# Keys of a graph layer gathered from one array of node rows and target rows through an index table

## The diff under test

The node stage stores to `rows1_d[0:N]` in place of `out`, and the target rows are in `rows1_d[N:N+E]`, which `x1_d` now names. A table `place_d` holds for each node the row that is valid for it: first its own number, then, put by POOL through `scai`, N plus the number of the target's last edge. POOL then looks up the place of each source (`placei`), and the key stage gathers with it. There are 50 units of 4 puts and 50 of 4 look-ups: 6 units in the block of the target gathers, 4 in that of the statistics, 70 in the node stage, 20 in the target stage. ACT issues 50 copies of 1 MB from `rows1_d` to `out`, 20 in the target stage and 30 in the key stage. Transfers of 125 edge rows are cut in 112 and 13 rows (`move_edges`).

```diff
 NT = E // TP
+HEAD = 112
 ROWE = 2 * TP
...
+def move_edges(eng, to, rows, sema):
+    for part in (slice(0, HEAD), slice(HEAD, TP)):
+        eng.dma_start(to[part], rows[part]).then_inc(sema, 16)
...
 def indexed(chunks, ready, transfers, first=0):
...
     xd_d = nc.dram_tensor("xd_d", (E, D), f32, kind="Internal").ap()
-    x1_d = nc.dram_tensor("x1_d", (E, D), f32, kind="Internal").ap()
+    rows1_d = nc.dram_tensor("rows1_d", (N + E, D), f32, kind="Internal").ap()
+    x1_d = rows1_d[N:N + E, :]
+    place_d = nc.dram_tensor("place_d", (N, 1), i32, kind="Internal").ap()
     s_d = nc.dram_tensor("s_d", (ECH, 128, CE), f32, kind="Internal").ap()
...
         scai = sb("scai", [TP, NT], i32)
+        edgei = sb("edgei", [TP, NT], i32)
+        placei = sb("placei", [TP, NT], i32)
+        id_put, id_get = ([nc.alloc_semaphore(name=f"id_{n}{t}") for t in range(TE)] for n in ("put", "get"))
+        copied = nc.alloc_semaphore(name="copied")
         tailc = sb("tailc", [TP, NT])
...
         v_step, t_done, c_done, rows_st = sem("v_step"), sem("t_done"), sem("c_done"), sem("rows_st")
+        numbered = sem("numbered")
         wraw = [buf[i][:, 0:128] for i in range(4)]
...
         CO, TA, NTA, INV, TCV, ZE, ON = range(7)
+        itself = bufs[0:TP, 4 * 512:4 * 512 + N // TP].bitcast(i32)
         row = store[0:1, PAD + 256 * 20:PAD + 256 * 20 + 512]
...
                 sp.dma_start(stay_d.rearrange("(r e) -> r e", e=ROWE), stay_b).then_inc(rows_st, 16)
+                sp.wait_ge(numbered, 2)
+                sp.dma_start(place_d.rearrange("(p n) o -> p (n o)", p=TP), itself).then_inc(rows_st, 16)
                 for c in range(2, 4):
                     load_nodes(sp, c, c)
-                sp.wait_ge(rows_st, 80)
+                sp.wait_ge(rows_st, 96)
...
                 pool.wait_ge(drawn, 3)
+                nc.gpsimd.iota(itself, pattern=[[1, N // TP]], base=0, channel_multiplier=N // TP).then_inc(numbered, 1)
+                nc.gpsimd.iota(edgei[:, :], pattern=[[TP, NT]], base=N, channel_multiplier=1).then_inc(numbered, 1)
...
+        UNITS = 2 * ECH
+        M_TARGET, M_NORM, M_NODES = 6, 10, 80
+        def place_units(pool, first, last):
...
+            for u in range(first, last):
+                if u == ECH:
+                    for t in range(TE):
+                        pool.wait_ge(id_put[t], 16 * ECH)
+                for t in range(TE):
+                    col = u % ECH * TE + t
+                    if u < ECH:
+                        nc.gpsimd.indirect_dma_start(place_d[:, :], bass.IndirectOffsetOnAxis(ap=scai[:, col:col + 1], axis=0),
+                                                     edgei[:, col:col + 1], None, bounds_check=N - 1, oob_is_err=False
+                                                     ).then_inc(id_put[t], 16)
+                    else:
+                        nc.gpsimd.indirect_dma_start(placei[:, col:col + 1], None, place_d[:, :],
+                                                     bass.IndirectOffsetOnAxis(ap=srci[:, col:col + 1], axis=0)
+                                                     ).then_inc(id_get[t], 16)
...
                     sp.wait_ge(b_tr, nth(c, 4))
-                    sp.dma_start(ea[k], edge_rows(edge_attr, c)).then_inc(b_attr[k], 16)
+                    move_edges(sp, ea[k], edge_rows(edge_attr, c), b_attr[k])
                 pipelined(sp, NCH, [(0, load), (2, load_attributes, ECH)])
...
                 target_rows(pool, AHEAD, ECH)
+                place_units(pool, 0, M_TARGET)
...
                     sp.wait_ge(e_load[c % RING], 16 * TE * (c // RING + 1))
-                    sp.dma_start(edge_rows(xd_d, there(c)), gx[c % RING]).then_inc(e_xd[c % RING], 16)
+                    move_edges(sp, edge_rows(xd_d, there(c)), gx[c % RING], e_xd[c % RING])
                 pipelined(sp, ECH, [(0, load), (1, keep)])
                 for r in range(RING):
-                    sp.wait_ge(e_xd[r], 16 * ((ECH + RING - 1 - r) // RING))
+                    sp.wait_ge(e_xd[r], 32 * ((ECH + RING - 1 - r) // RING))
...
                     load_half(sp, m, m)
+            @block.gpsimd
+            def _(pool):
+                place_units(pool, M_TARGET, M_NORM)
...
                     first = DUP if m >= HALVES - 2 else 0
-                    sp.dma_start(nodes(out, m, m % SLOTS, first), half(m % SLOTS, first)).then_inc(g_store[m % SLOTS], 16)
+                    sp.dma_start(nodes(rows1_d, m, m % SLOTS, first), half(m % SLOTS, first)).then_inc(g_store[m % SLOTS], 16)
                 pipelined(sp, HALVES, [(0, load), (5, keep)])
                     sp.wait_ge(g_store[k], 16 * ((HALVES + SLOTS - 1 - k) // SLOTS))
+            @block.gpsimd
+            def _(pool):
+                place_units(pool, M_NORM, M_NODES)
...
         earlier = len(held)
-        h_xd, h_keep, h_scat, h_qst = ([sem(f"h_{n}{k}") for k in range(4)] for n in ("xd", "keep", "scat", "qst"))
+        h_xd, h_keep, h_qst = ([sem(f"h_{n}{k}") for k in range(4)] for n in ("xd", "keep", "qst"))
         h_exp, h_z, h_idx, h_cut, h_sums, h_sq, h_var, h_std, h_rs = (
...
+        PIECE = N // ECH
+        COPIES = 20
+        def copy_piece(act, i):
+            act.dma_start(out[i * PIECE:(i + 1) * PIECE, :].rearrange("(p j) f -> p (j f)", p=16),
+                          rows1_d[i * PIECE:(i + 1) * PIECE, :].rearrange("(p j) f -> p (j f)", p=16)).then_inc(copied, 16)
         with nc.Block() as block:
...
                     sp.wait_ge(h_tr, nth(c, 4))
-                    sp.dma_start(xd[k], edge_rows(xd_d, c)).then_inc(h_xd[k], 16)
+                    move_edges(sp, xd[k], edge_rows(xd_d, c), h_xd[k])
...
                     sp.wait_ge(h_o, nth(c))
-                    sp.dma_start(edge_rows(x1_d, c), ob[k]).then_inc(h_keep[k], 16)
+                    move_edges(sp, edge_rows(x1_d, c), ob[k], h_keep[k])
...
                 for k in range(4):
-                    sp.wait_ge(h_keep[k], 16 * in_slot(k))
+                    sp.wait_ge(h_keep[k], 32 * in_slot(k))
                     sp.wait_ge(h_qst[k], 16 * in_slot(k))
...
                     act.sem_inc(q, 4)
+                def copy_nodes(c, k):
+                    if c % 5 < 2:
+                        copy_piece(act, c // 5 * 2 + c % 5)
...
                     nc.scalar.activation(qo[k], pQ[k % 2][:, 0:CE], ACT.Identity, bias=cols[:, BQ:BQ + 1]).then_inc(h_put, 1)
-                pipelined(act, ECH, [(0, exp), (2, rows), (7, relu), (9, put), (3, std)])
+                pipelined(act, ECH, [(0, exp), (2, rows), (7, relu), (9, put), (3, std), (0, copy_nodes)])
...
                 def add_bias(c, k):
-                    wait_stored(dve, h_scat[k], c, k, TE)
-                    wait_stored(dve, h_keep[k], c, k)
+                    wait_stored(dve, h_keep[k], c, k, 2)
                     dve.wait_ge(h_x1, nth(c))
...
                 release(earlier)
-                def ready(c, k):
-                    pool.wait_ge(h_o, nth(c))
-                indexed(ECH, *puts(pool, ob, ready, h_scat))
-                for k in range(4):
-                    pool.wait_ge(h_scat[k], 16 * TE * in_slot(k))
+                place_units(pool, M_NODES, UNITS)
+                for t in range(TE):
+                    pool.wait_ge(id_get[t], 16 * ECH)
...
                     pool.wait_ge(k_tr, nth(c, 4))
-                indexed(ECH, *fetches(pool, srci, out, gx, free, k_load))
+                indexed(ECH, *fetches(pool, placei, rows1_d, gx, free, k_load))
...
                     nc.scalar.copy(mx[k][:, 0:1], mx[(k - 1) % 4][:, CE:CE + 1]).then_inc(k_edge, 1)
-                pipelined(act, ECH, [(7, starts), (3, put), (7, put_scores), (9, edge), (0, std)])
+                def copy_nodes(c, k):
+                    if c < ECH - COPIES:
+                        copy_piece(act, COPIES + c)
+                pipelined(act, ECH, [(7, starts), (3, put), (7, put_scores), (9, edge), (0, std), (0, copy_nodes)])
+                act.wait_ge(copied, 16 * ECH)
...
                     sp.wait_ge(i_o, nth(c, 4))
-                    sp.dma_start(x1[k], edge_rows(x1_d, c)).then_inc(i_x1[k], 16)
+                    move_edges(sp, x1[k], edge_rows(x1_d, c), i_x1[k])
                 pipelined(sp, ECH, [(0, load), (3, load_rows)])
```

More of the change, by code:

```diff
@@ L558, in transpose @@
                     pe.wait_ge(b_norm, nth(c))
-                    pe.wait_ge(b_attr[k], loaded(c, k))
+                    pe.wait_ge(b_attr[k], loaded(c, k, 2))
                     pe.wait_ge(b_ht, nth(c, 2))
@@ L610, in target_rows @@
                     pool.wait_ge(e_norm, c - RING + 1)
-                    pool.wait_ge(e_xd[c % RING], 16 * (c // RING))
+                    pool.wait_ge(e_xd[c % RING], 32 * (c // RING))
                 for t in range(TE):
@@ L1136, in transpose @@
                     pe.wait_ge(h_x1, nth(c, 2))
-                    pe.wait_ge(h_xd[k], loaded(c, k))
+                    pe.wait_ge(h_xd[k], loaded(c, k, 2))
                     for t in range(TE):
```

(2 more changed lines are left out.)

## What the kernel has to compute

```python
h = relu(layernorm(x))
e = elu(batchnorm(concat(h[src], edge_attr) @ W1 + b1))
agg = segment_sum(e, dst) / max(count, 1)
x = x + elu(batchnorm(concat(h, agg) @ W2 + b2))      # all nodes; agg is zero off the targets
h = relu(layernorm(x))
q, k, v = h @ Wq.T + bq, h @ Wk.T + bk, h @ Wv.T + bv # 8 heads of 16
scores = sum(q[dst] * k[src], head) / 4
alpha = exp(scores - segment_max(scores, dst))[dst] / segment_sum(...)
return x + segment_sum(alpha * v[src], dst) @ Wo.T + bo
```

## Baseline

| what | before |
|---|---|
| median time of 3 runs | 2280.5 us |
| profiled execution: its own time, its span | 2268.06 us, 2266.3 us |
| busy: PE, DVE, ACT, POOL | 1665.5, 1819.9, 1372.4, 1312.7 us |
| granted TensorE clock, mean | 0.866 |
| DMA traffic | 373.48 MB, mean 165 GB/s |

### Its profile

The page is one execution under the profiler, slowest core; times in us unless marked ns, Lnnn a source line. Parts: engine busy times, 40 slices in busy tenths (PEclk is TensorE's granted clock), DMA queues, the critical chain, the costliest instruction groups (busy, mean ns, idle before and its releaser), DMA issues. The chain is left out here.

```text
span 2266.3 us, 32585 instructions
## 1 busy us (share of the span) xinstructions
PE 1665.5 (73%) x8368; PEld 1124.9 (50%) x8368; DVE 1819.9 (80%) x5917; ACT 1372.4 (61%) x2963; POOL 1312.7 (58%) x1010
## 2 busy tenths in 40 slices
PE   2888888427999899999985666643665667878872
PEld 2776776104666566666655454531222223766662
DVE  6999998897888599999986666644776777988881
ACT  3999999664666599999975666631222223333330
POOL 3666666587888100000004887878888870888887
PEclk9999999657999999999997889875767777898886
DMA  5766674025554377777753555552455556555541
GB/s 170 223 215 206 217 219 147 24 55 143 151 152 135 106 241 260 259 259 259 257 199 105 162 160 161 159 150 72 138 155 150 151 146 197 165 156 146 154 131 39
DMA packets 296173, 373.48 MB, mean 165 GB/s; under 512 B 73065, under 2 KB 249681, under 8 KB 289717
## 3 DMA queue, kind: packets, MB, share of 16 engines
q1 hardware_dynamic: 213252, 308.66, 42.5%
q0 software_dynamic: 80000, 62.14, 11.3%
q10 hardware_dynamic: 2736, 0.60, 0.1%
HBM read 231.98 MB, written 141.23 MB: 165 GB/s over the span
## 5 line engine op out<-in xcount | busy, mean ns | idle before, releaser
L1065 POOL DMA_INDIRECT out_rows<-xp,scai x200 | 248.5, 1242 | 527.6 <-DVE xp L1185 470.4
L1065 POOL DMA_INDIRECT out_rows<-bufs,scai x200 | 277.5, 1387 | 118.0 <-ACT bufs L1439 59.5
L391 POOL DMA_INDIRECT bufs<-in_x,srci x200 | 242.5, 1212 | 146.6 <-PE bank L563 67.4
L391 POOL DMA_INDIRECT xa<-out_rows,srci x200 | 276.2, 1381 | 66.6 <-issue 55.8
L181 ACT ACTIVATE ln<-ln,epsc 125x4 f32<-125x4 f32 (+1 forms) x202 | 56.8, 293 | 300.6 <-DVE ln L176 300.5
L552 PE MATMUL bank<-hn 128*128 128x129 f32 x1568 | 190.3, 280 | 61.3 <-ACT hn L519 58.6
L1033 PE MATMUL bank<-bufs,w2s 128*128 128x512 f32 x392 | 215.8, 632 | 18.7 <-DVE bufs L989 18.6
L552 PEld LDWEIGHTS bank<-hn 128*128 128x128 f32 x1568 | 181.0, 193 | 72.6 <-ACT hn L519 69.7
L1140 PE MATMUL bank<-ident,bufs 128*125 128x128 f32 x400 | 98.2, 334 | 122.2 <-DMA xa<-xd_d 118.6
L614 POOL DMA_INDIRECT xa<-in_x,dsti x104 | 138.6, 1332 | 54.7 <-issue 31.1
L1323 PE MATMUL bank<-ident,xa 125*128 125x125 f32 x200 | 42.5, 350 | 152.2 <-DVE xa L1289 152.2
(11 more groups left out here) (250 smaller groups left out, 5050.7 us busy)
## 6 DMA issues: line engine op xcount, KB each, us to landing
xa<-in_x SPq DMA_DIRECT2D x25, 1024.0 KB
xa<-in_x SPq DMA_DIRECT2D x50, 512.0 KB, 4.4
xp<-in_x SPq DMA_DIRECT2D x24, 1024.0 KB
xp<-in_x SPq DMA_DIRECT2D x48, 512.0 KB, 4.5
out_rows<-xa SPq DMA_DIRECT2D x48, 512.0 KB, 2.9
out_rows<-xp SPq DMA_DIRECT2D x48, 512.0 KB, 2.9
m_d<-hn SPq DMA_DIRECT2D x50, 250.5 KB, 3.2
hn<-m_d SPq DMA_DIRECT2D x50, 250.5 KB, 3.2
```

Source lines behind the costliest of these rows:

```text
L391: nc.gpsimd.indirect_dma_start(dest[k][:, t, :], None, table[:, :], bass.IndirectOffsetOnAxis(ap=index[:, col:col + 1], axis=0)).then_inc( ...
L1065: nc.gpsimd.indirect_dma_start(out[:, :], bass.IndirectOffsetOnAxis(ap=scai[:, col:col + 1], axis=0), rows[k][:, t, :], None, bounds_check ...
```

## Measured

Run time went down by 1.1%.

The kernel after takes 2255.0 us (median of 20 runs, 2237.2 to 2271.6) against 2282.1 us for the kernel before (20 runs, 2257.9 to 2293.9): ratio 0.9894, 95% interval 0.987 to 0.9918. It is 1.1% faster. The profiled execution has a span of 2251.7 us, 14.6 less than before.

The account below looks back on a forecast made before the run. The prediction took POOL's small transfers to hold the stages up to the node stage, and the engines' own work the target stage. 60 us lost, 58 won and 8 lost gave 2290 us, between 2245 and 2335.

Parts of the forecast that it names:

- 60 us lost ahead of the target stage: Target gathers, statistics and node stages: POOL's added small indirect transfers were to cost together about 60 us.
- 58 won in it: Target stage: without scatters, 50 chunks were each to gain 1.16 us, or 58 us in all.
- 8 lost behind it: Key stage: 200 gathers stay and 30 copies of 1 MB join a DMA share of 0.48, costing 8 us.
- I take 5.0 us with waits: Target stage: a chunk without scatters was to take 5.0 us, waits included, in place of 6.16.
- the 4.3: Target stage: DVE's own work was put at 4.3 us per chunk, from 203.2 us busy in 290.
- some load off: Target stage: split 125-row transfers were to relieve one part of the DMA engines; no size was given.
- forecast 18: Before the statistics stage: 24 puts at 1.5 us end at about 783, so it starts some 18 us late.
- forecast 17: Statistics stage: 16 more puts need 24 us where 7 were enough, 17 us more.
- forecast 25: Node stage: about 25 us more, once part of its old tail of 17 us is hidden.
- the forecast's 420 to 460: Node stage: POOL's 280 transfers at 1.50 to 1.65 us each need 420 to 460 us instead of 408.
- nothing for DMA: Node stage: no loss was counted for DMA, whose share there was already 0.69.
- The way to the other side: Puts cheaper than gathers (1.3 us) and target-stage chunks of 4.6 us: loss 30, gain 78, about 2240 us.

## Looking back

### Why the prediction was wrong: the target stage gained 92 us and not 58

The forecast was 2290 us between 2245 and 2335, most likely slower, from 60 us lost ahead of the target stage, 58 won in it and 8 lost behind it. The kernel came out 1.1% faster, at 2255.0 us. The time was in the range, the direction was not.

**The main cause of the outcome** is the target stage, which fell from 327.2 to 234.7 us. It had two limits, one under the other, and the change took both away. The upper was POOL, which issued four scatters of 1.54 us to each chunk of 500 edges, about 6.2 us. The lower was the single transfer of 125 rows. Other kernels separate them. With only the transfers cut into 112 and 13 rows, in the kernel before, the stage stayed at 330.5 us, for POOL's scatters still took 6.3 us per chunk. With the scatters gone, the transfers whole and no copies it took 285.2 us: 42 gained. With the transfers cut as well it took 216.2 us: 69 more. The copies then gave back 18.5, which makes 234.7. But with scatters gone, copies in and transfers whole it took 336.2 us, and the kernel 2367.6 us, 4% more than before. So the gain hangs on the two-line cut of the transfers as much as on the scatters. Each length is from one execution; the same stage in three kernels that share it took 229.9, 234.7 and 235.0 us.

**The step that failed** is "I take 5.0 us with waits" for a chunk of the target stage, 0.7 us above the 4.3 that the forecast had for VectorE's busy time. It came to 4.35 us, and VectorE was busy 94.5 us in 100. No row gave the 0.7; it was a supplement for waits, and with both limits gone hardly any were left. The 4.3 was itself a little high: VectorE is busy 211 us in the whole stage before and 204 after, so 4.2 and 4.1 per chunk. Without the copies a chunk takes 3.99 us by the count from first operation to first operation (part of the work of the 50 chunks lies outside it) and VectorE is busy 99.8 us in 100, so the copies and not VectorE's own waits stand between 3.99 and 4.35. Fifty chunks at 0.65 us are 32 of the 35 us that the gain was short by. The cut of the transfers had no term of its own; it was named only as taking "some load off". Without it the forecast's 5.0 would have been close for a kernel with no copies (5.24 measured), and far off with them (6.27). So the 5.0 was too slow for what the cut made of the stage, and the cut is what the forecast did not price.

**Lost ahead of the target stage: forecast 60 us, measured 71.6.** The mechanism was right. POOL's 24 puts behind the last gather held the next block: it began 16.0 us later (forecast 18), and VectorE sat idle before it 25.5 us instead of 8.2. The 16 puts in the statistics stage lengthened it by 20.1 (forecast 17), and the node stage grew by 35.5 us (forecast 25). With no index transfers ahead of the node stage, that stage began at 776.7 us instead of 812.2, and the kernel took 2208.7 us.

In the node stage POOL's 280 transfers took 456 us, 1.63 each and so at the upper end of the forecast's 420 to 460, and the next stage began 4.3 us after the last one. The forecast came to 450 for the stage (425.3 and 25), so it was short by the pace of POOL. The 17 us that passed between the last VectorE work and the next stage before are not part of this sum, since POOL ends the stage in every kernel that has these transfers: 454 to 461 us. VectorE itself finished later too, 442 us after the start of the stage instead of 408 (422 to 429 in four other kernels with the puts there), while puts of 4 bytes brought the DMA share to 1.01. With look-ups in place of puts VectorE took its old 408 us again and the stage was still 458 us long, so this second cost did not show in the time. The forecast put nothing for DMA, on the ground of a share of 0.69 in a row on the node stage. That row began 36 us ahead of the node stage; inside the stage the share was 0.75, and VectorE and ScalarE were busy all the time and not 94% of it:

```profile
880.00:930.00 50.00, 47.66 (x247) 30.36 (x246) 50.00 (x112) 50.00 (x112) 0.00 (x0) 1.00 0.75 259
```

**The key stage: forecast 8 us lost, measured 1.7 against before.** The price of the copies was about right: with no copies the stage took 358.7 us, 8.4 less than with them. It was 365.4 before the change; the 7 us between the two are near the spread of this stage among kernels in which it is the same (363.1 to 368.2 us), and no run isolates them. What the forecast left out is that 20 copies in the target stage cost 18.5 us there (216.2 us against 234.7). The values and output stage, for which the forecast had no term, was 4.6 us longer.

**The way to the other side** was named with the wrong half. It wanted puts at 1.3 us with issue, and they took 1.49 ahead of the node stage and 1.59 in it; it wanted 4.6 us per chunk, and 4.35 came. The gain of 92.5 us outweighed the 77.9 us lost elsewhere; at 4.6 us per chunk, 78 by the forecast's sum, the two would have been even.

The Trainium skill, "DMA: Bandwidth & Descriptors", in the section on why a DMA increments its semaphore by 16, says that a transfer is spread over the largest number of DMA engines up to 16 that divides the outermost size on both of its sides, and that one issued by SyncE or ScalarE takes the lowest-numbered engines. By this rule 125 rows go to 5 engines, 112 to 16 and 13 to 13. The runs agree with it: in the target stage before, SyncE took 2.6 us to issue a store of four tiles of 125 rows, and 0.38 us for each part when only the transfers were cut. Its issue of the query store, 128 rows and never cut, fell as well, from 2.96 to 0.39 us (medians), so a long issue tells of what lies ahead in the queues and not of that one transfer. An estimate by that rule, from rows: 237 GB/s at a DMA share of 0.69 from 740 to 1170 us before is 343 GB/s for 16 engines, or 21.5 for one; the 256 KB of a chunk on five engines need 2.4 us, two such transfers 4.8, and the query store, 256 KB on 16 engines and so 16 KB on each, 0.7. That is 5.5 us per chunk, and with whole transfers and no copies 5.24 was measured. That these are five particular engines no row here shows, since the profile gives only their mean share, 0.47 in that stage.

The Trainium skill, on the same page, gives 512 bytes in its specifications as the least size for full rate, and says that below it the DMA engine does a read-modify-write. That small transfers cost more than their bytes agrees: with the puts the DMA share rose from 0.75 to 1.01 while the traffic fell from 259 to 220 GB/s. But reads of as many 4-byte elements brought the share only to 0.84, so it is not the size alone; that the writing back makes the difference is not shown.

**What stays open.** That a load or store of 125 rows fills a few DMA engines rests on the estimate above and not on a trace of single engines; that cutting it frees the stage is measured. Taking out the scatters also took out their writes: before the change VectorE waited 89.1 us in that stage for scatters to land. That POOL issued the 200 scatters nearly without a pause speaks for its issuing as the limit, but no run separates the two. With single transfers the first edge layer ended later: its successor began scanning at 447.6 and 436.9 us in two kernels against 417.6 in the kernel after. But four kernels with the same first stage as the kernel after differ among themselves by 10 us (417.6 to 428.0), and the kernel before had whole transfers and 419.0. So how much of it is the transfers isn't known.

### What to carry to other kernels

A stage can be held by two limits, and then lifting the lower alone measures nothing (330.5 us against 327.2) and lifting the upper alone only the distance to the lower (42 of the 111 us that both gave without the copies). Before a cost is taken out, ask what each other queue of that stage has in hand, the issuing time of its DMA queue included. When both are gone and the engines have several chunks of buffers between them, as here, start the forecast from the busiest engine's own time per chunk (4.1 us here, 3.99 to 4.35 measured), and price what is newly added. And work that "an idle engine" is to do must end before its block does: 40 small transfers on POOL ahead of two block boundaries cost 36 us, and the same 40 behind them next to nothing.

### What the runs showed of the hardware

- An indirect transfer of 125 elements takes POOL 1.19 to 1.21 us in the median and 0.30 between two, be it rows of 512 bytes or elements of 4 bytes, to DRAM or from it. Over a busy stage the pace is 1.54 to 1.63 us each.
- Puts of 4 bytes to DRAM, 31 to 33 transfers of 125 in 50 us, raised the DMA share from about 0.75 to 1.01 and lowered the traffic of the node stage from 259 to 220 GB/s (to between 230 and 253 in four other kernels with the same puts); as many reads raised the share to 0.84 and lowered nothing. A put landed 8.0 us after issue, a scatter of rows before the change 4.3 (medians).
- A copy of 1 MB from DRAM to DRAM, issued in 16 pieces, is not free where the mean DMA share is 0.72: 20 of them cost 18.5 us in the target stage, 0.9 us each; next to whole 125-row transfers they cost 51 us (336.2 against 285.2), 2.5 us each, though the mean share there was only 0.47.
- A mean DMA share of 0.47 does not mean that DMA has room: in that stage TensorE waited 69.5 us in 41 waits for the loads of 125-row tiles (its first wait, of 39.0 us, left out), and cutting the 125-row transfers took 69 us off it.
